# A four-layer graph network on eight cores: more heads turned by DMA in the third attention, and weighting in three bursts

**Profiler page.** The page is one execution under the profiler, slowest core; times in us unless marked ns, Lnnn a source line. Parts: engine busy times, 40 slices in busy tenths (PEclk is TensorE's granted clock), DMA queues, the critical chain, the costliest instruction groups (busy, mean ns, idle before and its releaser), DMA issues.

```text
span 545.8 us, 11698 instructions; the slowest of 8 cores (541.8 to 545.8 us)
## 1 busy us (share of the span) xinstructions
PE 505.3 (93%) x4378; PEld 340.5 (62%) x4378; DVE 451.5 (83%) x895; ACT 424.3 (78%) x732; POOL 286.0 (52%) x207
## 2 busy tenths in 40 slices
PE   7978999999999998889999999899998899999994
PEld 4546656666668873656576667546955566666663
DVE  3798999999759865999989998584259998999977
ACT  4488999998738846799999998486148999999970
POOL 5254358586842212599766556428115466564431
PEclk9997999999999998999999999999999999999999
DMA  7694795847636502855473645300028574644431
GB/s 203 172 219 114 196 188 87 197 86 202 90 87 185 170 23 81 190 107 144 80 145 72 149 83 83 131 1 2 1 90 191 74 150 79 155 78 59 78 61 77
DMA packets 119703, 62.45 MB, mean 114 GB/s; under 512 B 103616, under 2 KB 110528, under 8 KB 119520
## 3 DMA queue, kind: packets, MB, share of 16 engines
q1 hardware_dynamic: 119520, 61.64, 50.5%
q0 software_dynamic: 128, 0.07, 0.1%
HBM read 25.97 MB, written 1.05 MB: 50 GB/s over the span
## 4 chain that ended last, share of the span: by engine, by line
PE 59%; DVE 18%; ACT 13%; issue 7%; DMA 2%; POOL 0%; SPq 0%; DVEq 0%; POOLq 0%; ACTq 0%
PE bank_tr L936 17%; PE bank_sc L528 12%; PE bank_sc L927 9%; DVE probs L1419 8%; PE bank_o L1012 8%; PE bank_o L943 6%; ACT probs L1269 5%; PE bank_sc L1148 2%; ACT pt L1233 2%; PE bank_tr L1051 2%; PE bank_sc L1145 2%; DVE pt L631 2%; DVE pt L1476 1%; ACT pt L580 1%; DMA pt<-in_x_cols 1%
## 5 line engine op out<-in xcount | busy, mean ns | idle before, releaser
L1269 ACT ACTIVATE probs<-probs,low_units 128x1024 f32<-128x1024 f32 x168 | 192.4, 1145 | 20.0 <-DVE low_units L1419 15.6
L1419 DVE CUSTOM_DVE_ANT_0 probs<-bank_sc,ring_adj 128x1024 f32<-128x1024 f32 x168 | 202.9, 1216 | 1.1 <-PE bank_sc L927 0.5
L936 PE MATMUL bank_tr<-ident,probs 128*128 128x128 f32 x1216 | 166.3, 278 | 14.4 <-ACT pt L1233 7.9
L936 PEld LDWEIGHTS bank_tr<-ident,probs 128*128 128x128 f32 x1216 | 137.1, 142 | 59.4 <-issue 21.2
L927 PE MATMUL bank_sc<-k_cat,q_cat 96*128 96x512 f16 (+1 forms) x384 | 112.4, 384 | 7.2 <-DVE low_units L1419 6.2
L1476 DVE COPY pt<-bank_tr 128x512 f32<-128x512 f32 x136 | 93.5, 688 | 20.6 <-PE bank_tr L936 18.7
L1233 ACT ACTIVATE pt<-bank_tr 128x512 f32<-128x512 f32 x160 | 92.9, 587 | 14.8 <-PE bank_tr L936 14.2
L1012 PE MATMUL bank_o<-pt,v_sb 128*32 128x256 f32 x1152 | 100.3, 384 | 0.0
L943 PE MATMUL bank_o<-pt,v_parts 128*32 128x256 f16 x576 | 78.0, 274 | 1.7 <-ACT pt L1233 1.7
L943 PEld LDWEIGHTS bank_o<-pt,v_parts 128*32 128x32 f16 x576 | 48.9, 96 | 38.4 <-issue 33.9
L927 PEld LDWEIGHTS bank_sc<-k_cat,q_cat 96*128 96x128 f16 (+1 forms) x384 | 34.0, 99 | 30.5 <-DVE low_units L1419 12.2
(11 more groups left out here) (144 smaller groups left out, 772.7 us busy)
## 6 DMA issues: line engine op xcount, KB each, us to landing
ring_adj<-in_adj SPq DMA_DIRECT2D x32, 512.0 KB, 5.7
q_cat<-pt SPq DMA_DIRECT2D x30, 128.0 KB, 2.9
staged<-in_w_late SPq DMA_DIRECT2D x15, 256.0 KB, 5.2
k_cat<-pt SPq DMA_DIRECT2D x18, 128.0 KB, 2.3
k_cat<-pt SPq DMA_DIRECT2D x9, 256.0 KB, 4.2
x_sb<-in_x_rows SPq DMA_DIRECT2D x1, 1024.0 KB, 7.7
pt<-staged SPq DMA_TRANSPOSE x64, 3.1
rows<-in_rows SPq DMA_DIRECT2D x1, 896.0 KB, 9.8
```

The source lines that it names most:

```text
L936: last = pe.transpose(bank_tr[:, turn.bank((*key, i)), q * P:(q + 1) * P], src[:, (4 * i + q) * P:(4 * i + q + 1) * P], ident[:, :])
L1269: act.activation(probs_slot(a, s), probs_slot(a, s), ACT.Exp, scale=-1.0, bias=lift_slot(s) if by_dma(a, s) else low_slot(s), accum_out=su ...
L1419: dve.tensor_tensor_reduce(probs_slot(a, u), bank_sc[:, 2 * (u % 2):2 * (u % 2) + 2, :], ring_adj[:, tile % 4, :], -1.0, BIG, ALU.add, ALU ...
```

**Timings so far.**

- median of 3 runs (lowest, highest): 548.29 us (547.22, 548.55)
- the profiled execution: time, span of its slowest core: 547.81 us, 545.8 us
- busy share: TensorE, VectorE, ScalarE, GpSimd: 93%, 83%, 78%, 52%
- splitting one unit on GpSimd: high part (L809), low part (L814): 1.047 us, 2.147 us
- clip of an adjacency tile on GpSimd (L784): 2.77 us
- addition to the row minimum of a DMA unit (L1424, VectorE): 0.154 us
- chain that ended last: TensorE, VectorE, ScalarE, issue: 59%, 18%, 13%, 7%

**Task.**

```python
# layer 0                                        (layer 3 alike: log(clip(adj, 1e-8)), then W_o and a layer norm)
scores = einsum('bihd,bjhd->bhij', Q, K) / sqrt(hd)
scores = scores + (soul_bias + log(adjacency + EPS))[:, None, :, :]
attn = softmax(scores, axis=-1)
out = einsum('bhij,bjhd->bihd', attn, V).reshape(B, N, D)
# layer 2
logits = einsum('bhnd,bhmd->bhnm', q, k) / sqrt(Hd) + (2.0 * adj - 1.0)
weights = softmax(logits) * (0.25 + 0.75 * adj)
weights = weights / maximum(weights.sum(-1), 1e-06)
attended = einsum('bhnm,bhmd->bhnd', weights, v)
```

**Modification.** In groups 1, 3, 5 and 7 of the third attention the units of two heads (u % 4 of 0 and 1) go by GpSimd and DMA, not of one. The split units have two homes in turn, in all attentions, and GpSimd waits for the transposition of the unit before the last. Unit 5 of such a group has a slot of its own for its probabilities. In every group of every attention the weighting is three bursts (steps 1, 4 and 6, of 3, 3 and 2 key tiles) where it was four (steps 1, 3, 4 and 6, of 2 each). The clip of the adjacency is written as two operations (a minimum with 3e38, then the maximum). ScalarE's second copy of every 16 units is that of unit 10, not 9.

```diff
+DMA_HEADS = ((1, 1), (1, 1), (1, 2))
+def dma_heads(a, group):
+    return DMA_HEADS[a][group % 2]
 def by_dma(a, u):
-    return u % 4 == 0
+    return u % 4 < dma_heads(a, u // 8)
...
-def dma_home(u):
-    return u // 4 % 2, u // 8 % 2
+def split_buffer(nth):
+    return (nth - 1) % 2
+def split_turned(nth):
+    return 16 * ((nth + 1) // 2)
...
-    return "act" if a and u % 16 == 9 else "dve"
+    return "act" if a and u % 16 == 10 else "dve"
...
-    split_p = [home.bitcast(F16).rearrange("p (s n) -> p s n", s=2)
-               for home in (w_o_both[:, :, :, :].rearrange("p a c n -> p (a c n)"), late_bytes, late_bytes)]
+    split_p = [[home.rearrange("p (s n) -> p s n", s=2) for home in pair] for pair in (
+        (w_o_both[:, :, :, :].rearrange("p a c n -> p (a c n)").bitcast(F16),
+         rows[:, 2:6, :].rearrange("p i n -> p (i n)").bitcast(F16)),
+        (late_bytes, w_qkv[0][:, 0:2].rearrange("p i s c n -> p (i s c n)")),
+        (late_bytes, w_up[:, 0].rearrange("p c n -> p (c n)")))]
+    more_probs = w_down[:, 1].rearrange("p f n -> p (f n)").bitcast(F32)
...
+    def slot_of(a, u):
+        return PROBS + u % 4 if u % 8 == 4 or (u % 8 == 5 and by_dma(a, u)) else u % PROBS
...
-                pool.tensor_scalar(tile, tile, ADJ_MIN, None, ALU.max).then_inc(p_clip, 1)
+                pool.tensor_scalar(tile, tile, BIG, ADJ_MIN, ALU.min, ALU.max).then_inc(p_clip, 1)
...
-                for v in before:
-                    n, b = dma_home(v)
-                    pool.wait_ge(turned_in[0][n][b], dma_count(a, v))
-                    pool.wait_ge(p_split, nth - 1)
+                if nth > 2:
+                    pool.wait_ge(turned_in[0][split_buffer(nth)], split_turned(nth - 2))
+                    pool.wait_ge(p_split, nth - 2)
                 pool.tensor_scalar(hi, whole, 1.0, 0.0, ALU.mult, ALU.add).then_inc(p_hi, 1)
...
-                heads = v_sb[:, :, :].rearrange("p m (g x) -> p m g x", g=2)[:, :, :, 0:HD]
+                heads = v_sb[:, :, :].rearrange("p m (g x) -> p m g x", g=2)[:, :, :, 0:HD * max(DMA_HEADS[a])]
...
-                return pe.matmul(bank_o[0:HD, :], v_parts[:, v_part, m, group % 2, :],
-                                 pt_parts[:, group % 2, :, p_part, m, :].rearrange("p (n j) q -> p n j q", n=2)[:, :, 0, :],
+                return pe.matmul(bank_o[HD * j:HD * j + HD, :], v_parts[a][:, v_part, m, group % 2, HD * j:HD * j + HD],
+                                 pt_parts[:, group % 2, :, p_part, m, :].rearrange("p (n j) q -> p n j q", n=2)[:, :, j, :],
...
-                    tiles = [(), (0, 1), (), (2, 3), (4, 5), (), (6, 7), ()][m]
+                    tiles = [(), (0, 1, 2), (), (), (3, 4, 5), (), (6, 7), ()][m]
...
                         for m in tiles:
-                            if by_dma(a, 8 * group):
-                                weigh_parts(group, m, 0)
-                            for j in range(by_dma(a, 8 * group), HG):
+                            for j in range(dma_heads(a, group)):
+                                weigh_parts(a, group, j, m, 0)
+                            for j in range(dma_heads(a, group), HG):
                                 h = HG * g + j
                                 last = pe.matmul(
                                     bank_o[32 * j:32 * j + 32, :], v_sb[:, m, h * HD:(h + 1) * HD],
...
-                            if by_dma(a, 8 * group):
-                                weigh_parts(group, m, 1)
-                                last = weigh_parts(group, m, 2)
+                            for term in (1, 2):
+                                for j in range(dma_heads(a, group)):
+                                    last = weigh_parts(a, group, j, m, term)
```

More of the change, by code:

```diff
@@ L97, in wait_free @@
             eng.wait_ge(emptied[self.owner[k]], self.nth[k])
+DMA_HEADS = ((1, 1), (1, 1), (1, 2))
+def dma_heads(a, group):
+    return DMA_HEADS[a][group % 2]
 def by_dma(a, u):
-    return u % 4 == 0
+    return u % 4 < dma_heads(a, u // 8)
 DMA_UNITS = [(a, u) for a in range(3) for u in range(UNITS) if by_dma(a, u)]
 DMA_NTH = {key: i + 1 for i, key in enumerate(DMA_UNITS)}
-def dma_home(u):
-    return u // 4 % 2, u // 8 % 2
-def dma_count(a, u):
-    return 16 * sum(dma_home(v) == dma_home(u) for _, v in DMA_UNITS[:DMA_NTH[a, u]])
+def split_buffer(nth):
+    return (nth - 1) % 2
+def split_turned(nth):
+    return 16 * ((nth + 1) // 2)
 LOGS_AT = [{12: 0, 16: 1, 25: 2, 30: 3, 41: 4, 46: 5}, {4: 0, 9: 1, 23: 2, 30: 3, 38: 4, 46: 5},
@@ L337, in graph_layers @@
     var_eps, rstd = small[:, 224:232], small[:, 232:240]
-    low_units = sb("low_units", [P, 8])
-    v_parts = sb("v_parts", [P, 2, NT, 2, HD], F16)
-    late_bytes = staged[:, 1:3, :].rearrange("p i n -> p (i n)")
-    split_p = [home.bitcast(F16).rearrange("p (s n) -> p s n", s=2)
-               for home in (w_o_both[:, :, :, :].rearrange("p a c n -> p (a c n)"), late_bytes, late_bytes)]
+    low_units = sb("low_units", [P, 12])
+    v_small = sb("v_parts", [P, 2, NT, 2, HD], F16)
+    v_parts = [v_small, v_small, w_down[:, 0].rearrange("p f n -> p (f n)").rearrange(
+        "p (s m g x) -> p s m g x", s=2, m=NT, g=2)]
+    late_bytes = staged[:, 1:3, :].rearrange("p i n -> p (i n)").bitcast(F16)
+    split_p = [[home.rearrange("p (s n) -> p s n", s=2) for home in pair] for pair in (
[4 more added lines that the diff above has]
+    more_probs = w_down[:, 1].rearrange("p f n -> p (f n)").bitcast(F32)
     pt_parts = flat.bitcast(F16).rearrange("p (b u s m q) -> p b u s m q", b=2, u=8, s=2, m=NT)
@@ L368, in graph_layers @@
     v_lift, p_hi, p_split, p_v = sem("v_lift"), sem("p_hi"), sem("p_split"), sem("p_v")
-    turned_in = [[[sem(f"turned_in{part}{n}{b}") for b in range(2)] for n in range(2)] for part in range(2)]
+    turned_in = [[sem(f"turned_in{part}{i}") for i in range(2)] for part in range(2)]
     y_out = sem("y_out")
@@ L397, in turned_by, with low_slot, lift_slot, before_in_slot @@
                    if not by_dma(a, u) and turn.owner[turn.index[(a, "P", u, i)]] == owner)
+    def slot_of(a, u):
+        return PROBS + u % 4 if u % 8 == 4 or (u % 8 == 5 and by_dma(a, u)) else u % PROBS
     def probs_slot(a, u):
-        if u % 8 == 4:
+        slot = slot_of(a, u)
+        if slot == PROBS:
             return qkv_bytes[:, 0:N] if a == 0 else spare[:, :]
-        return probs[:, u % PROBS, :]
-    def low_slot(u):
-        at = u % PROBS if u % 8 != 4 else PROBS
+        return more_probs if slot > PROBS else probs[:, slot, :]
+    def low_slot(a, u):
+        at = slot_of(a, u)
         return low_units[:, at:at + 1]
-    def lift_slot(u):
-        at = PROBS + 1 + u // 4 % 2
+    def lift_slot(a, u):
+        at = PROBS + 2 + 2 * (u // 4 % 2) + u % 4
         return low_units[:, at:at + 1]
-    def before_in_slot(u):
-        return u - (8 if u % 4 == 0 else 4)
+    def before_in_slot(a, u):
+        return max((v for v in range(u) if slot_of(a, v) == slot_of(a, u)), default=-1)
     def first_turned(a, u):
-        return u % 8 == (1 if by_dma(a, u // 8 * 8) else 0)
+        return u % 8 == dma_heads(a, u // 8)
     def sp_turn_unit(sp, a, u):
-        group, (n, b) = u // 8, dma_home(u)
+        group, b, nth = u // 8, u // 8 % 2, DMA_NTH[a, u]
         if group >= 2:
@@ L436, in sp_turn_unit @@
         for part, split in enumerate((p_hi, p_split)):
-            sp.wait_ge(split, DMA_NTH[a, u])
-            sp.dma_start_transpose(pt_parts[:, b, u % 8, part], split_p[a][:, part]).then_inc(turned_in[part][n][b], 16)
+            sp.wait_ge(split, nth)
+            sp.dma_start_transpose(pt_parts[:, b, u % 8, part], split_p[a][split_buffer(nth)][:, part]
+                                   ).then_inc(turned_in[part][split_buffer(nth)], 16)
     def gat_bank(n):
@@ L728, in _ @@
             sp_stack_rest(sp, 3)
-            for u in range(0, UNITS, 4):
-                sp_turn_unit(sp, 2, u)
-                if u % 16 == 12 and u < 32:
+            for u in range(UNITS):
+                if by_dma(2, u):
+                    sp_turn_unit(sp, 2, u)
+                if u % 16 == 13 and u < 32:
                     pair_done(2, u // 16)
@@ L800, in split_unit @@
             def split_unit(a, u):
-                nth, whole, (hi, lo) = DMA_NTH[a, u], probs_slot(a, u), (split_p[a][:, part] for part in range(2))
-                before = [v for b, v in DMA_UNITS[:nth - 1] if b == a][-1:]
+                nth, whole = DMA_NTH[a, u], probs_slot(a, u)
+                hi, lo = (split_p[a][split_buffer(nth)][:, part] for part in range(2))
                 pool.wait_ge(a_exp, exps_before[a] + u + 1)
-                for v in before:
-                    n, b = dma_home(v)
-                    pool.wait_ge(turned_in[0][n][b], dma_count(a, v))
-                    pool.wait_ge(p_split, nth - 1)
+                if nth > 2:
+                    pool.wait_ge(turned_in[0][split_buffer(nth)], split_turned(nth - 2))
+                    pool.wait_ge(p_split, nth - 2)
```

(48 more changed lines are left out.)

**After the run.** New time over old: 0.9954, so close to no change.

The kernel with the change takes 545.96 us (median of 21 runs), the kernel before 548.29 us in the same comparison. The ratio is 0.9954, with a 95% interval of 0.9938 to 0.9971: 0.46% or 2.5 us faster (the two medians lie 2.3 us apart), where 4.6 us were forecast (543.7 us, range 540.3 to 547.3). Some runs of most of these kernels take longer, up to 610 us, with the cores of a die at a lower granted clock; the ratios leave them out, the medians don't.

What follows compares the result with a forecast made beforehand. The prediction took the attentions as bound by three almost equally full engines, TensorE leading, VectorE setting the second head's gain; -4.3 - 1.1 = -5.4 us, with 0.8 us taken back, gave 543.7 us, range 540.3 to 547.3.

Steps and rivals of the forecast that it cites:

- the second head: Odd groups of the third attention: eight more units by DMA, each sparing VectorE 0.54 us, 4.3 us that should all show.
- The engines are nearly equally full: Attentions: TensorE leads, VectorE and ScalarE follow within some 5%, so a saving counts only as far as all three save.
- the weighting hardly grows: Weighting on TensorE: two key tiles take 1.00 us; fp16 terms of two heads run beside the fp32 heads.
- uneven hand-over between odd and even groups: Between odd and even groups: 0.8 us of the forecast saving taken back.
- One burst less per group: 24 groups: 0.14 us less each, 3.4 us on TensorE, of which a third, 1.1 us, was counted as gain.
- The way to the other side: Every group: the three-tile burst starves VectorE of scores, 0.43 us in each of 24, 10.3 us lost, 553 us.
- The second home: Split units: a second home takes away GpSimd's wait for the transposition; no separate gain in the sum.
- GpSimd keeps up: GpSimd gets 8 x 3.2 us more work; four splits fill 12.8 us of a group's roughly 14 us.

**Why the prediction was half right.**

It said faster, and the time fell by 2.5 us of the 4.6 forecast. The main cause of the gain is the second head by DMA: without it, all else kept, the kernel took 548.02 us, with it 545.96. The main cause of the shortfall is that, of the two units that each odd group gave to the DMA, only the second shortened anything; what the first one spared became a wait of TensorE (1.06 us for 0.19 before).

**The engines are nearly equally full, and a saving counts only as far as all share it: right as an average, wrong within a group.** The prediction took this balance for each group. Within a group the engines take turns: in one step TensorE is ahead and waits for VectorE to free a score bank, in the next it carries a burst, the turned reciprocals, the output product and transposes, and VectorE starves.

**The second head, "eight times 0.54 us, 4.3 us; it should all show": the step that failed.** The 0.54 us a unit was VectorE's saving, taken as the smallest of the three. Within the third attention the second head was worth 2.4 us (115.8 to 113.4 us from the first to the last score addition, VectorE's addition of the mask, as median of the cores; 112.6 on the cores at full clock). The work did leave: 7.0 us of transposes on TensorE, 4.2 us of copies on VectorE. The unit at place 5 of an odd group is turned as the next, even group starts, and the three even groups behind an odd one became 1.4 us shorter each, more than VectorE (0.54) or TensorE (1.08) was spared; why so much more is open. The unit at place 1 is turned just ahead of scores that wait for VectorE anyway. Its transposes became a wait of 1.06 us, and the step right behind, in which VectorE lacks scores, grew from 3.34 to 4.00 us from one score addition to the next. Two runs show that order, and not fullness, was the limit. With the burst of three moved ahead of those scores, and the normalisation that it waits for one unit earlier, the third attention took 110.0 us and the kernel 542.37 us, with the same work on every engine. The earlier normalisation alone took 546.42 us. That the weighting hardly grows was right: two key tiles take 1.00 us with two heads in fp16 parts as with one (479.00 to 480.00 us in the trace). The 0.8 us that the forecast took back for an uneven hand-over between odd and even groups named the right place and was too small: 1.9 us of the 4.3 were missing.

**Part of it went to the clock.** In group 1 of the third attention the same wait grew from 0.33 to 1.21 us, and on four of eight cores the granted clock fell behind it, which cost each of those 1.6 us in the step that follows. In each of the four kernels with that wait some cores lost clock there; in the three that keep it at 0.33 us, and in the one where it is gone, none did. The time is that of the slowest core, and in the profiled run this is one of the four. The prediction had no such term.

**One burst less per group, 1.1 us: wrong.** With four bursts put back the kernel took 546.00 us against 545.96. Per group one burst less was to spare TensorE 0.14 us. The three bursts gained 1.0 us in the first attention, which has no output product between its groups, and lost 0.5 us in each of the others. The way to the other side that the prediction named, a burst of three that starves VectorE by 0.43 us, is real, but only in some steps: with one head, the step with the output product went from 3.02 to 3.34 us, in three groups of the second and three of the third attention. With bursts of two, three and three tiles that step became shorter again (3.57 us for 4.00) and another one longer in nearly every group, 550.49 us in all.

**The second home, counted as nothing but a wait less for GpSimd.** With two homes, the clip in two operations and the changed owner of one copy, and nothing else of the change, the first two attentions were 0.5 and 0.3 us shorter; the time, 547.14 us, isn't clear of the kernel before. Which of the three it was is open. As the forecast had nothing for them, up to 0.8 of the 2.9 us that the three attentions became shorter are luck.

**GpSimd keeps up: right of GpSimd, but not of the DMA behind it.** Four splits an odd group fitted. Inside the third attention one core of eight waited 0.57 us for a turned unit, and at its end TensorE waits 1.9 us on all of them for the last one. In the first attention the weighting waited 2.2 and 2.4 us for a unit in the second home on two cores, the slowest among them, where before no weighting waited for the DMA; the transpositions took 8.1 us there. What this cost the time is not separated from the rest.

**What to carry to other kernels.**

Equal busy shares over a stretch don't mean that a saving on all engines shortens it. For each piece of work that goes, look at what follows it in its engine's queue: if that is an operation that waits for another engine anyway, the saving turns into a wait, until independent work is moved into its place. Fewer and longer bursts are no gain by themselves: each hold-up of the scores moves to another step, and only the order that put the burst into an existing wait paid (542.37 us). And when more work goes to a DMA, look for waits on every core, as they can fall on two of eight.

**What the runs showed of the hardware.**

TensorE idle for 1.05 us and, some five microseconds on, for 1.21 us, with work between, was followed on one core by a granted clock of 0.67 over three microseconds (between its two levels of 1.2 and 2.4 GHz, as a mean). Another core with the same two idle stretches kept 1.00. Between those cores lie 1.6 us. With the second stretch at 0.33 us all cores kept 1.00 there. The Trainium skill (TensorE: Matmul & The Clock Gate, "What's actually happening") says that "the default state is throttled, and activity releases the throttle", and that the point of a change of clock against the program differs from run to run. A fall behind idle stretches, on some cores only (0.67 on one, 1.00 on another), agrees with that.

GpSimd's maximum of a 128 x 1024 fp32 tile with a constant took 2.77 us as one operation, and 1.04 us as a minimum and a maximum in one instruction.
